# Four token tiles of the output projection inside the last attention batches, and GpSimd's gated sums and the weight transposes re-timed

**Profile.** One profiled execution on the slowest core, in us unless ns is written; L12 is line 12 of the kernel. 1 busy time (PEld: TensorE's weight loads), 2 busy tenths in 40 slices (PEclk: granted clock), 3 DMA queues, 4 the chain that ended last, 5 costly groups with the idle time before them and its releaser, 6 DMA issues.

```text
span 2483.1 us, 35367 instructions
## 1 busy us (share of the span) xinstructions
PE 2395.5 (96%) x12682; PEld 2069.6 (83%) x12682; DVE 1646.3 (66%) x2647; ACT 979.8 (39%) x1673; POOL 400.4 (16%) x193
## 2 busy tenths in 40 slices
PE   7998999999999699799999998999999999999999
PEld 6997878788786388688999998999999978888887
DVE  6425777777777445679888899777777764445442
ACT  3212444454454412444544544444444342232321
POOL 1000254444545500001111110000000000000000
PEclk9998999999998799999999999999999999999999
DMA  7534555555544355567777775778788887565652
GB/s 228 176 90 134 143 140 147 133 136 147 135 122 109 99 150 159 163 226 231 241 228 223 239 250 172 227 231 248 249 257 240 243 267 232 149 186 161 185 165 81
DMA packets 380377, 455.75 MB, mean 184 GB/s; under 512 B 127072, under 2 KB 325344, under 8 KB 367056
## 3 DMA queue, kind: packets, MB, share of 16 engines
q1 hardware_dynamic: 380240, 453.93, 62.2%
HBM read 273.43 MB, written 179.96 MB: 183 GB/s over the span
## 4 chain that ended last, share of the span: by engine, by line
PE 51%; DVE 2%; issue 1%; DMA 0%; POOL 0%; ACT 0%; POOLq 0%; SPq 0%; DVEq 0%
PE bank L85 17%; PE bank L86 17%; PE bank L87 17%; DVE g_XL L91 0%; DVE g_WL L91 0%; DMA stash<-h_scratch 0%; DVE g_su L1781 0%; DMA h_scratch<-g_Sh 0%; DVE stash L1786 0%; DVE stash L1247 0%; DVE stash L1245 0%; DVE stash L1244 0%; ACT g_WH L1419 0%; POOLq L1526 0%; POOL g_Sh L1652 0%
## 5 line engine op out<-in xcount | busy, mean ns | idle before, releaser
L85 PE MATMUL bank<-g_XH,g_WH 128*128 128x448 f32 (+1 forms) x2254 | 840.3, 373 | 30.0 <-DVE g_XL L91 15.2
L86 PE MATMUL bank<-g_XL,g_WH 128*128 128x448 f32 (+1 forms) x2254 | 838.4, 372 | 0.0
L87 PE MATMUL bank<-g_XH,g_WL 128*128 128x448 f32 (+1 forms) x2254 | 838.1, 372 | 0.0
L85 PEld LDWEIGHTS bank<-g_XH,g_WH 128*128 128x128 f32 x2254 | 424.8, 188 | 82.7 <-DVE g_WL L91 18.4
L87 PEld LDWEIGHTS bank<-g_XH,g_WL 128*128 128x128 f32 x2254 | 424.8, 188 | 46.4
L86 PEld LDWEIGHTS bank<-g_XL,g_WH 128*128 128x128 f32 x2254 | 424.9, 189 | 45.8
L91 DVE TENSOR_TENSOR g_WL<-stash,g_WH 128x512 fp32r<-128x512 f32 (+1 forms) x365 | 283.6, 778 | 96.9 <-ACT g_WH L1216 63.8
L697 DVE TENSOR_REDUCE a_nm<-bank 112x1 f32<-112x375 f32 x512 | 265.0, 531 | 116.7 <-PE bank L832 113.1
L1216 ACT ACTIVATE g_WH<-stash 128x512 fp32r<-128x512 f32 x340 | 211.5, 629 | 313.6 <-PE bank L87 282.2
L801 ACT ACTIVATE a_pr<-bank 125x448 f32<-125x448 f32 x384 | 203.9, 547 | 205.7 <-PE bank L908 151.7
L1781 DVE TENSOR_TENSOR g_su<-bank,g_su 128x448 f32<-128x448 f32 x280 | 172.3, 615 | 56.8 <-PE bank L87 54.6
(11 more groups left out here) (138 smaller groups left out, 3466.7 us busy)
## 6 DMA issues: line engine op xcount, KB each, us to landing
stash<-in_L_ffn_w SPq DMA_DIRECT2D x168, 256.0 KB, 5.2
weight_scratch<-stash SPq DMA_DIRECT2D x28, 1024.0 KB, 7.7
weight_sum_scratch<-stash SPq DMA_DIRECT2D x26, 1024.0 KB, 9.2
h_scratch<-g_Sh SPq DMA_DIRECT2D x112, 224.0 KB, 6.9
down_scratch<-xT SPq DMA_DIRECT2D x98, 256.0 KB, 5.9
stash<-in_ctx SPq DMA_DIRECT2D x48, 500.0 KB
stash<-h_scratch SPq DMA_DIRECT2D x25, 896.0 KB, 6.3
a_qst<-q_scratch SPq DMA_DIRECT2D x96, 224.0 KB, 4.7
```

Source lines behind the costliest of these rows:

```text
L85: pe.matmul(acc, lh, rh, start=first, stop=False, skip_group_check=onto)
L86: pe.matmul(acc, lh, rl, start=False, stop=False, skip_group_check=onto)
L87: return pe.matmul(acc, ll, rh, start=False, stop=last, skip_group_check=onto)
```

**Timings so far.**

| | before |
|---|---|
| time, median of 3 (lowest to highest) | 2496.27 us (2486.98 to 2497.21) |
| profiled execution: time, span | 2484.85 us, 2483.1 us |
| TensorE (PE) busy | 2395.5 us, 96% of the span |
| VectorE (DVE) / ScalarE (ACT) / GpSimd (POOL) busy | 1646.3 / 979.8 / 400.4 us |
| mean granted clock of TensorE | 0.984 of full speed |

**Computes.**

```python
# x (16, 112, 1024), ctx (16, 375, 1024), float32; 32 query heads, 8 key/value heads of 32
def attn(query, key, Wq, Wk, Wv, Wo):
    q = (query @ Wq).reshape(b, sq, 32, 32).transpose(0, 2, 1, 3)
    k = (key @ Wk).reshape(b, sk, 8, 32)...;  v = (key @ Wv)...   # each repeated for 4 query heads
    scores = jnp.einsum('bhqd,bhkd->bhqk', q, k) * 32 ** -0.5
    out = jnp.einsum('bhqk,bhkd->bhqd', softmax(scores), v)
    return out.transpose(0, 2, 1, 3).reshape(b, sq, 1024) @ Wo

def ffn(x, ...):          # w1, w3 (3584, 1024), w2 (1024, 3584), one scale per 128 x 128 block
    h = silu(linear(x, w1, w1_scale)) * linear(x, w3, w3_scale)
    return linear(h, w2, w2_scale)

x = x + attn(layernorm(x), ctx, Wq, Wk, Wv, Wo)
x = x + ffn(layernorm(x), ...)
```

**Modification.** Wo is loaded during batch 13 instead of 14, split in eight steps of batch 14, and tiles 0 to 3 of the projection are computed in small units (three matmuls of 512 columns each, c being one of eight row blocks and n one of two column halves) between the steps of batches 14 and 15; ScalarE copies their sums to SBUF. The split Wo lies where the split key/value weights and the transposed context lay (`arena`), so SBUF places are now given by hand. `mixing` starts with tile 4, with three pairs of PSUM banks instead of one, and the norms and transposes of tiles 0 to 3 run beside tiles 4 and 5. In `ffn`, the four weight transposes of a group stand in one row at product 3, the scaling ahead of them two products earlier, GpSimd's gated sums wait until VectorE has split the fourth operand of a group, and the stores of hidden values move behind a weight store.

```diff
+        WO_ROWS = (0, 1, 2, 3, 4, 5, 7, 10)
+        EARLY = 4
+        early_in = [stash[:, r, :].rearrange("p (c q) -> p c q", q=P) for r in (11, 0, 1, 2)]
+        early_out = [stash[:, r, :].rearrange("p (n q) -> p n q", n=2) for r in (3, 4, 5, 7)]
...
+        arena = nc.alloc_sbuf_tensor_at("arena", [P, 20 * D], f32r, offset=FREE)
+        wo_h, wo_l = (arena[:, i * KT * D:(i + 1) * KT * D].rearrange("p (c n) -> p c n", n=D)
+                      for i in range(2))
+        at_h, at_l = (arena[:, (16 + 2 * i) * D:(18 + 2 * i) * D].rearrange(
+            "p (s c q) -> p s c q", s=2, q=P) for i in range(2))
...
+        def load_wo(sp, cs):
             rows = wo.rearrange("(g r j d) n -> g j r d n", g=NG, r=R, j=J)
-            for c in range(KT):
+            for c in cs:
                 for r in range(R):
-                    sp.dma_start(wo_raw[r * HD:(r + 1) * HD, c, :], rows[c // J, c % J, r]
-                                 ).then_inc(wo_loaded, 16)
-        def load_tile(sp, t):
+                    sp.dma_start(stash[r * HD:(r + 1) * HD, WO_ROWS[c], :],
+                                 rows[c // J, c % J, r]
+                                 ).then_inc(wo_loaded[c // (KT // 2)], 16)
+        def load_early(sp, t):
+            last = ((t + 1) * P - 1) // SQ
+            for stored in o_stored:
+                sp.wait_ge(stored, 16 * (last + 1))
+            sp.dma_start(early_in[t], a_scr[:, :, t * P:(t + 1) * P]
+                         ).then_inc(early_loaded[min(t, 1)], 16)
...
+        def act_split_wo(c):
+            nc.scalar.wait_ge(wo_loaded[c // (KT // 2)], 16 * R * (KT // 2))
+            nc.scalar.activation(wo_h[:, c, :], stash[:, WO_ROWS[c], :], ACT.Copy
+                                 ).then_inc(wo_hi, 1)
+        def dve_split_wo(c):
+            nc.vector.wait_ge(wo_hi, c + 1)
+            to_lo(wo_l[:, c, :], stash[:, WO_ROWS[c], :], wo_h[:, c, :]).then_inc(wo_lo, 1)
+        def act_split_early(t):
+            nc.scalar.wait_ge(early_loaded[min(t, 1)], 16 * (EARLY - 1 if t else 1))
+            wait(nc.scalar, y_made, 2 * (t - 1))
+            nc.scalar.activation(at_h[:, t % 2, :, :], early_in[t], ACT.Copy).then_inc(at_hi, 1)
+        def dve_split_early(t):
+            nc.vector.wait_ge(at_hi, t + 1)
+            to_lo(at_l[:, t % 2, :, :], early_in[t], at_h[:, t % 2, :, :]).then_inc(at_lo, 1)
+        def y_product(pe, acc, t, n, c):
+            cols = slice(n * FB, (n + 1) * FB)
+            last = split_product(pe, acc, (at_h[:, t % 2, c, :], at_l[:, t % 2, c, :]),
+                                 (wo_h[:, c, cols], wo_l[:, c, cols]), c == 0, c == KT - 1)
+            if c == KT - 1:
+                last.then_inc(y_made, 1)
...
+                WO_AT = dict(zip((0, 2, 4, 7, 9, 12, 15, 17), range(KT)))
+                EARLY_SPLIT = {(B - 2, 0): 0, (B - 2, 19): 1, (B - 1, 1): 2, (B - 1, 12): 3}
+                EARLY_COPY = {(B - 2, 22): 0, (B - 1, 9): 1, (B - 1, 25): 2}
+                EARLY_AT = {(B - 2, s + 3): [(0, c, n) for n in range(2)]
+                            for s, c in WO_AT.items()}
+                units = [(t, c, n) for t in range(1, EARLY) for c in range(KT) for n in range(2)]
+                for k, s in enumerate(range(23, 31)):
+                    EARLY_AT[B - 2, s] = units[k:k + 1]
+                for s in range(STEPS):
+                    EARLY_AT[B - 1, s] = units[8 + s:9 + s]
+                EARLY_END = units[8 + STEPS:]
+                def early_bank(t, n):
+                    return (pj_bank if t != 2 else s_bank)[n]
+                def copy_early(t):
+                    nc.scalar.wait_ge(wo_lo, KT)
+                    for n in range(2):
+                        nc.scalar.wait_ge(y_made, 2 * t + n + 1)
+                        nc.scalar.activation(early_out[t][:, n, :], early_bank(t, n)[:, :], ACT.Copy
+                                             ).then_inc(early_copied, 1)
+                def early_product(pe, t, c, n):
+                    if c == 0:
+                        pe.wait_ge(nm_lo, B - (t < 2))
+                        if t == 3:
+                            pe.wait_ge(early_copied, 2 * (t - 2) + n + 1)
+                        elif t == 1:
+                            pe.wait_ge(early_copied, n + 1)
+                        pe.wait_ge(at_lo, t + 1)
+                    if t == 0 and n == 0:
+                        pe.wait_ge(wo_lo, c + 1)
+                    y_product(pe, early_bank(t, n)[:, :], t, n, c)
...
-                            if isinstance(b, int) and b == B - 2:
+                            if isinstance(b, int) and b == B - 3:
                                 sp.wait_ge(t_done, NT * B)
-                                sp.wait_ge(v_moved, B)
-                                load_wo(sp)
+                                load_wo(sp, range(KT // 2))
+                                load_early(sp, 0)
...
+                            if isinstance(b, int) and b == B - 3:
+                                load_wo(sp, range(KT // 2, KT))
+                            if isinstance(b, int) and b == B - 2:
+                                for t in range(1, EARLY):
+                                    sp.wait_ge(wo_lo, t)
+                                    load_early(sp, t)
...
-                        load_tile(sp, 0)
+                        load_attention(sp, EARLY)
+                        sp.wait_ge(wo_lo, KT)
+                        load_x(sp, 0)
+                        load_x(sp, 1)
...
+                                if isinstance(b, int) and (b, s - 1) in EARLY_SPLIT:
+                                    dve_split_early(EARLY_SPLIT[b, s - 1])
+                                if isinstance(b, int) and b == B - 2 and s - 1 in WO_AT:
+                                    dve_split_wo(WO_AT[s - 1])
...
+                                if isinstance(b, int) and b == B - 2 and s == 0:
+                                    act.wait_ge(v_done, NC * B)
+                                if isinstance(b, int) and (b, s) in EARLY_SPLIT:
+                                    act_split_early(EARLY_SPLIT[b, s])
+                                if isinstance(b, int) and b == B - 2 and s in WO_AT:
+                                    act_split_wo(WO_AT[s])
+                                if isinstance(b, int) and (b, s) in EARLY_COPY:
+                                    copy_early(EARLY_COPY[b, s])
                         each(act, body)
                         copy_out(B - 1, 1)
                         copy_sums(B - 1, 1)
+                        copy_early(EARLY - 1)
...
+                                for unit in EARLY_AT.get((b, s), ()) if isinstance(b, int) else ():
+                                    early_product(pe, *unit)
                         each(pe, body)
+                        for unit in EARLY_END[:len(EARLY_END) // 2]:
+                            early_product(pe, *unit)
                         each(pe, body)
+                        for unit in EARLY_END[:len(EARLY_END) // 2]:
+                            early_product(pe, *unit)
                         sums(B - 1, 1)
+                        for unit in EARLY_END[len(EARLY_END) // 2:]:
+                            early_product(pe, *unit)
...
+            TURN = {EARLY: (0, 1), EARLY + 1: (2, 3), NT_TOK - 1: (NT_TOK - 3, NT_TOK - 2)}
+            for t in range(EARLY + 2, NT_TOK - 1):
+                TURN[t] = (t - 2,)
...
+            def o_bank(t, n):
+                return sets[(t - EARLY) % 3][n]
...
+                    load_attention(sp, EARLY + 1)
+                    load_scales(sp)
+                    load_raw(sp, 0)
...
+                    for t in range(NT_TOK):
+                        if EARLY <= t and t + 2 < NT_TOK:
+                            sp.wait_ge(at_lo, t + 1)
+                            load_attention(sp, t + 2)
+                        sp.wait_ge(y_done, 2 * t + 2)
+                        if t + 2 < NT_TOK:
+                            load_x(sp, t + 2)
+                        if t == 10:
+                            ahead.load_raw(sp)
...
-                        split_attention(0)
-                        act.wait_ge(wo_loaded, 16 * R * C)
-                        for c in range(C):
-                            nc.scalar.activation(w_h[:, c, :], wo_raw[:, c, :], ACT.Copy
-                                                 ).then_inc(w_hi, 1)
-                        split_attention(1)
...
+                    split_attention(EARLY)
+                    split_attention(EARLY + 1)
+                    for t in range(EARLY, NT_TOK):
+                        if t == EARLY:
+                            place_scales(act)
+                        if EARLY + 2 <= t + 1 < NT_TOK:
+                            split_attention(t + 1)
+                        for n in TURN[t]:
+                            out_x(n)
+                        ahead.scalar(t)
+                    out_x(NT_TOK - 1)
...
```

(109 more changed lines are left out.)

265 lines of the change are left out of this document (95 added, 170 removed).

**Outcome.** Run time stayed within half a per cent, down by 0.49%.

The changed kernel takes 2484.47 us, the kernel before 2489.55 us in the same comparison (medians of 20 runs each): a ratio of 0.9951, 95% interval [0.9932, 0.9969]. That is 5 us less, beyond the noise, but far from the 37 us forecast, and outside the range. The 5 us depend on how many runs fell in which; group against group the change is worth some 13 to 16 us, still less than half of the forecast.

The account below looks back on a forecast made before the run. It took attention's end to be bound by nothing of TensorE's own and mixing by TensorE; 50 - 3 (transposes) - 8 (tail) - 2 (stalls) = 37 us less gave 2459 us, range 2440 to 2482.

Parts of the forecast that it names:

- the 37 us forecast: Whole kernel: 50 us off the path, less 3 transposes, 8 tail, 2 stalls, makes 37 us less; 0.91 faster.
- mixing gives back some 45 us: Head of mixing: tile 4 begins near 862 us, not 912; up to 50 us less, against 3 transposes and 2 stalls.
- the tail grows by 8 us: Attention batches 14 and 15: tail 8 us longer; VectorE some 36 us in batch 14, TensorE's 21 us mostly in gaps.
- the feed-forward re-timing is worth less than 3 us: Feed-forward stage: TensorE is the limit, re-timing on VectorE and GpSimd worth within 3 us, left out of the sum.
- The slower side: End of attention: units waiting for splits and loads delay exponentials, tail grows over 45 us, about 2510 us; slower 0.04.

**Why the prediction missed: a longer tail of attention.**

The main cause: doing four tiles of the output projection inside the last two attention batches lengthened attention by 36.9 us (its last reciprocal ended at 892.3 us instead of 855.3), and this ate nearly all of the 39.9 us by which the stage behind it became shorter. What is left, 12 us in two profiled executions, is 3 us of that exchange and 9 us of the feed-forward stage, 7.4 of them by its re-timing.

- **That mixing gives back some 45 us: right in its mechanism, 5 us too large.** The step was that tile 4 begins at the head of mixing, so that 50 us leave it, less 3 us for transposes and 2 us for stalls at its head. Tile 4's first matmul came 4.5 us behind attention's end, where it had come 54.8 us behind, so the 50 us did leave:

```profile
896.81 0.79 PE L86 MATMUL bank<-arena 128*128 128x512 f32 x1 [5.23 <-DVE arena L92]
```

  The charge against them was 10.4 us instead of 5: tiles 4 and 5, beside which the norms and transposes of the four early tiles run, took 15.4 and 15.5 us instead of 11.8 each (the transposes waited 7.0 us for ScalarE's copies), and from the last projection matmul to the first feed-forward matmul it was 16.2 us instead of 13.2. So from attention's end to the first feed-forward group the kernel took 162.9 us instead of 202.8, 39.9 us less.
- **That the tail grows by 8 us: wrong, and the term that failed.** It grew by 36.9 us, 4.6 times as much. The term added up VectorE's work in batch 14 (36 us) and put TensorE's 21 us of batch 15 into its gaps. But batch 14 lasted 49.4 us to the first exponential of batch 15 with VectorE busy for 33.8 of them: the engines there hand a small result round at every step, so work put into one engine's order delays the others, and the sum of one engine's work does not tell how long the batch takes.
- **What it consists of.** Batch 14's first exponential came 9.9 us later (1.7 of them from ahead of batch 13), batch 14 was 16.7 us longer, batch 15 7.9 us, and 2.4 us lie between and behind. Taking away one suspect at a time brought attention's end forward: the order of the DMA queue put right (Wo no longer ahead of the row maxima, the attention rows no longer behind a late store) by 10.9 us, one matmul instead of three in each early unit by 9.7 us, VectorE's splits of Wo made tiny by 4.2 us. A second execution of the same attention ended 3.0 us earlier than the one that these are measured against, so each can be some 3 us too large; the medians of the lower groups of times fell by 10.1 us (two runs only), 7.1 and 4.3 us. The three were not tried together, and they need not add up; the rest, a third or more, was not isolated and its cause stays open. Candidates are the copies that ScalarE makes of Wo and of the early tiles (8.5 us of its time between the first exponentials of batches 14 and 15), and the one matmul in each early unit that stayed.
- **The queue was not in the sum at all.** In front of batch 14, SyncE issued 16 Wo transfers in 8.42 us, in front of two small transfers of row maxima which the next exponential needed, and ScalarE stood idle for 9.94 us. Later three loads stood behind a store that waited for a scaling, and ScalarE waited 3.8 us for them.
- **Gaps on TensorE are not free.** In batch 15 the kernel before ran exponentials at ScalarE's pace, 12 in 5.34 us:

```profile
826.89 5.34 ACT L801 ACTIVATE a_pr<-bank 125x448 f32<-125x448 f32 x12 [0.21 <-PE bank L908]
```

  After, each waits for TensorE, which puts three matmuls of 512 columns (0.23 us each) between two of its score products:

```profile
856.49 0.55 ACT L933 ACTIVATE a_pr<-bank 125x448 f32<-125x448 f32 x1 [0.36 <-PE bank L1050]
857.39 0.55 ACT L933 ACTIVATE a_pr<-bank 125x448 f32<-125x448 f32 x1 [0.35 <-PE bank L1050]
858.29 0.55 ACT L933 ACTIVATE a_pr<-bank 125x448 f32<-125x448 f32 x1 [0.35 <-PE bank L1050]
```

  A step of 0.44 us became one of 0.90 us. TensorE's idle time lay in a few long waits for GpSimd's sums (8.5 us before, 0.2 us after), and the units were spread over steps where it had none. With one matmul instead of three in each unit, batch 15 took 22.4 us from its first to its last exponential instead of 24.8.
- **VectorE's splits cost more than their length.** They were priced at 1.22 us, as measured in mixing; in the last batches they took 1.79 us in the mean, the longest 4.62 us, with a GpSimd sum of 4.0 us beside it. With the split of Wo cut to 8 columns one still took 3.63 us and ended with such a sum. The Trainium skill, page "SBUF — State Buffer", section "SBUF: two separate sides", says that VectorE (with two SBUF inputs, against a GpSimd instruction that reads SBUF) and GpSimd hold a port pair exclusively for a whole instruction, and the other blocks; by that rule, this trace agrees: 3.63 us against 0.10 to 0.16 us for the same operation with no GpSimd instruction beside it.
- **That the feed-forward re-timing is worth less than 3 us: wrong.** The first half of the stage took 477.5 us instead of 486.5, and 7.4 of these 9 us are the re-timing's. The step reasoned that TensorE is the limit there; it is in most groups, but from 1040 to 1140 us it waited 5.2 us for VectorE's sums (`g_su`), 1.8 us after. With the re-timing alone put into the kernel before, that wait was 1.9 us, and groups 4, 5 and 25 lost the 7.4 us that they had taken above the others; with the early projection alone the wait stayed at 5.7 us and the three groups as long as before. The longest of these waits, 2.7 us in group 5, came with a group 4.6 us longer: behind it the granted clock was 0.57 over 4 us, in which 13 matmuls started instead of 21. The other 1.6 us, in group 1, came with the early projection: there the clock fell to 0.57 behind a wait before and stayed at 1.00 after. The re-timing is the part that paid.
- **The slower side** that was named, TensorE's units waiting for splits and loads and so holding up scores and exponentials, was right in part: the chain was held up, by 37 us instead of the 45 us at which nothing would have been left of the exchange. But TensorE waited only 1.7 us for splits from 806 to 855 us; what held the chain, as far as it was isolated, was the queue's order and the units' own length.

**What to carry to other kernels.**

Work moved into another stage's gaps has to be priced step by step: per step, which engine hands over last, and does it have time left in that step, not in the sum of the stage. Before adding transfers to a queue, look at which small transfer behind them is on the path. And when a stage is called limited by one engine, check its first few rounds for waits separately: here a group with one wait of 2.7 us was 4.6 us longer.

**What the runs showed of the hardware.**

TensorE has two paces in the feed-forward stage, at a granted clock of 1.00 in both. The same 100 us (1200 to 1300) of the changed kernel, of the one with the early projection alone (its feed-forward stage as before) and of the one with the re-timing of that stage alone:

```profile
1200.00:1300.00 100.00, 100.00 (x501) 93.84 (x501) 83.68 (x132) 49.77 (x84) 15.01 (x12) 1.00 0.75 234
```

```profile
1200.00:1300.00 100.00, 100.00 (x486) 90.50 (x485) 86.31 (x127) 46.18 (x79) 17.89 (x12) 1.00 0.71 221
```

```profile
1200.00:1300.00 100.00, 100.00 (x485) 90.48 (x485) 81.11 (x128) 47.72 (x81) 14.27 (x12) 1.00 0.75 236
```

Matmuls of 448 columns start every 0.200 us or every 0.207 us, 501 or 486 in 100 us, with no idle time in either. Over 24 groups of 84 matmuls (16.80 or 17.36 us each) that is 13 us, about as much as the whole difference between the profiled executions before and after, which both ran the stage at 0.200 us. A pace lasted for hundreds of microseconds: with early projection alone TensorE ran at 0.200 us until its waits near 1125 us and at 0.207 us behind them, up to the second half. The second half can also run at it: with one matmul instead of three in each early unit, the first half ran at 0.200 us and the second at 0.207, 465.0 us instead of 448.9 for 27 groups. What chooses the pace was not found. The gap of some 14 us between the two groups of times of the changed kernel fits it, and so does a like gap of the kernel before, but of these two kernels only executions of the lower groups were profiled, so for the upper ones this is inferred.
